# Decoder layer, one core: front and self-attention with laid-out inputs and fp32 scores in four row groups

**Trace summary.** How to read it: one execution, slowest core, us unless ns; L and a number is a source line. 1 busy time by engine, 2 the same in 40 slices (tenths; PEclk the granted TensorE clock), 3 DMA queues, 4 the chain that set the end, 5 groups by cost and what they waited for, 6 DMA issues and landing times.

```text
span 331.9 us, 4633 instructions
## 1 busy us (share of the span) xinstructions
PE 293.3 (88%) x1613; PEld 186.0 (56%) x1613; DVE 198.4 (60%) x385; ACT 160.7 (48%) x337; POOL 96.3 (29%) x129
## 2 busy tenths in 40 slices
PE   3799598699999999889998999999998799978882
PEld 2244344256546556556775666665777467646661
DVE  6081123053346535587868766776746768966694
ACT  2325212035547465646655676666443424543571
POOL 6800000400000001154755444454453435301011
PEclk9858756589999999989999999999999979999997
DMA  6859999800600000079000000000000000000010
GB/s 205 235 155 159 276 160 164 236 1 18 202 1 3 3 1 0 2 112 129 2 0 1 2 0 2 0 0 2 0 1 2 0 1 2 1 2 0 0 34 33
DMA packets 23271, 17.81 MB, mean 54 GB/s; under 512 B 10888, under 2 KB 19280, under 8 KB 23248
## 3 DMA queue, kind: packets, MB, share of 16 engines
q1 hardware_dynamic: 18912, 15.42, 19.4%
q0 software_dynamic: 4336, 2.10, 4.6%
HBM read 16.40 MB, written 2.62 MB: 57 GB/s over the span
## 4 chain that ended last, share of the span: by engine, by line
PE 53%; DVE 20%; DMA 8%; SPq 7%; ACT 6%; issue 4%; POOL 0%; POOLq 0%; ACTq 0%
DVE xrcp L1451 6%; PE ps L894 5%; DMA head_scratch<-dlo 5%; PE ps L828 4%; PE ps L844 4%; ACT QA L1221 3%; PE ps L624 3%; DVE xs L1494 3%; PE ps L845 3%; PE ps L941 3%; PE ps L650 3%; PE ps L663 2%; DVE xmneg L1433 2%; DMA wckv<-in_L_xattn_w_kc_kv 2%; PE ps L756 2%
## 5 line engine op out<-in xcount | busy, mean ns | idle before, releaser
L1229 ACT ACTIVATE probs<-ps 128x512 f32<-128x512 f32 x64 | 38.3, 598 | 49.8 <-PE ps L872 49.2
L1433 DVE TENSOR_REDUCE xmneg<-ps 128x1 f32<-128x512 f32 x64 | 42.7, 685 | 15.9 <-PE ps L845 15.8
L1399 DVE TENSOR_REDUCE mneg<-ps 128x2 f32<-128x512 f32 x32 | 22.0, 690 | 50.3 <-PE ps L624 50.1
L527 POOL TENSOR_TENSOR psums<-psums,probs 128x512 f32<-128x512 f32 x30 | 38.7, 1291 | 17.0 <-ACT probs L1229 15.4
L844 PE MATMUL ps<-KA,QA 128*128 128x512 f32 x64 | 31.4, 491 | 7.8 <-DVE xmneg L1433 7.0
L523 POOL TENSOR_TENSOR psums<-probs 128x512 f32<-128x512 f32 x15 | 19.2, 1279 | 49.6 <-ACT probs L1229 49.6
L486 POOL TENSOR_TENSOR rstd<-mv,eps_col 128x1 f32<-128x1 f32 x12 | 2.6, 218 | 103.2 <-DVE mv L1380 103.0
L894 PE MATMUL ps<-probs,kv_dup 128*64 128x256 f32 x256 | 32.4, 396 | 0.0
L1451 DVE RECIPROCAL xrcp<-ps 128x256 f32<-128x256 f32 x16 | 28.1, 1756 | 4.1 <-PE ps L881 3.6
L1221 ACT ACTIVATE QA<-ps 64x256 fp32r<-64x256 f32 x64 | 24.2, 378 | 11.2 <-PE ps L828 10.0
L1426 DVE TENSOR_TENSOR QB<-ps,QA 64x256 fp32r<-64x256 f32 x32 | 13.5, 421 | 23.1 <-ACT QA L1221 22.6
(11 more groups left out here) (188 smaller groups left out, 539.5 us busy)
## 6 DMA issues: line engine op xcount, KB each, us to landing
wq<-in_L_xattn_Wq SPq DMA_DIRECT2D x4, 512.0 KB, 4.3
wo<-in_L_xattn_Wo SPq DMA_DIRECT2D x4, 512.0 KB, 6.3
wcq<-in_L_xattn_w_kc_q SPq DMA_DIRECT2D x4, 384.0 KB, 4.3
head_scratch<-dhi SPq DMA_DIRECT2D x4, 256.0 KB
head_scratch<-dlo SPq DMA_DIRECT2D x4, 256.0 KB
KS<-head_scratch SPq DMA_DIRECT2D x4, 256.0 KB, 7.2
QS<-head_scratch SPq DMA_DIRECT2D x4, 256.0 KB, 8.1
x_nat<-in_x SPq DMA_DIRECT2D x1, 512.0 KB, 4.3
```

Of the source, the lines that this page charges most:

```text
L527: g.tensor_tensor(psums[:, s, :], psums[:, s, :], probs[:, s, kc, :], ALU.add).then_inc(xadd_sb, 1)
L1229: a.activation(probs[:, n % 2, kc, :], ps[:, 2 + u % 2, :], ACT.Exp).then_inc(xexp_sb, 1)
L1433: v.tensor_reduce(xmneg[:, n % 4, qt, hh:hh + 1], ps[:, u % 2, :], AX.X, ALU.max, negate=True).then_inc(xmax_sb, 1)
```

**Old kernel.**

| | us |
|---|---|
| median of 2 runs | 336.84 (331.91 to 341.76) |
| the profiled execution, its own time | 333.69 |
| its span in the profile | 331.9 |
| PE busy, of the span | 293.3 (88%) |
| DVE busy | 198.4 (60%) |
| ACT busy | 160.7 (48%) |
| POOL busy | 96.3 (29%) |
| moved by DMA | 17.81 MB, 23271 packets |

**Computes.**

```python
# self-attention: latent (64) projections, 16 heads of 16 values;
# heads 0-7 of q and k are plain, heads 8-15 are the same 128 values rotated
q_lat = x @ Wq_down.T + bq_down;  kv_lat = x @ Wkv_down.T + bkv_down
q_half = q_lat @ Wq_up.T + bq_up; q = concat([q_half, rotary(q_half)], -1)
k_half = kv_lat @ Wk_up.T + bk_up; k = concat([k_half, rotary(k_half)], -1)
v = kv_lat @ Wv_up.T + bv_up
x = layernorm(x + (softmax(q k^T / 4) v) @ Wo.T + bo)
# cross-attention on ctx (2, 512, 64), 16 heads; per head
#   q_r = ((x Wq^T) w_kc_q) W_qr ;  k_r = rope(ctx) W_kr ;  out = (attn rope(ctx)) w_kc_kv^T Wo^T
x = layernorm(x + xattn(x, ctx))
# mixture of experts: 8 experts, top 2, bf16, and one shared expert in fp32
x = layernorm(x + moe(x))
```

**Modification.** All inputs are laid out and packed ahead of the launch (`packed_inputs`): transposed x and weights, padded heads, rotary tables, identity. Each head has 17 rows (one for the negated maximum, sixteen of values) at a row group of 32, four heads to one tile `QK`. Scores are plain fp32 matmuls at row groups 0 to 3; in a round two heads make maxima scores and two heads of an earlier group make exponential scores. The negated maxima are transposed from a padded tile and added into `QK` by DVE. The weight chain is multiplied from the right, in columns of 64. `head_scratch`, the stacks, and the transposes of the weights are gone. The order of work of cross-attention and of the experts is otherwise the same.

```diff
-            sp.dma_start(x_nat[:], x_rows).then_inc(ld_x, 16)
...
-                    sp.dma_start(scratch[half, kq, :, 0:HD, :], dhi[:, kq, half, :].bitcast(F32)).then_inc(scratch_w[half], 16)
...
-                        sp.dma_start(dst[:, slots, :].bitcast(F32), src).then_inc(stack_ld[half], 16)
...
-                    sp.dma_start(QS[r0:r0 + 2, h // 2, b * SEQ:(b + 1) * SEQ].bitcast(F32),
-                                 mT[2 * hh:2 * hh + 2, i % 2, :].bitcast(F32)).then_inc(m_ld[i], 16)
...
+            sp.dma_start(f1_sb[:], f1).then_inc(ld_f1, 16)
+            sp.dma_start(f1b_sb[:].rearrange("p c t -> p (c t)"), f1b).then_inc(ld_f1b, 16)
+            sp.dma_start(f3_sb[:], f3).then_inc(ld_f3, 16)
+            for g in range(4):
+                sp.dma_start(wa_sb[:, g, :], wa[g]).then_inc(ld_wa[g], 16)
+                sp.dma_start(wb_sb[:, g, :], wb[g]).then_inc(ld_wb[g], 16)
+                sp.dma_start(wu_sb[:, g, :], wu[g]).then_inc(ld_wu[g], 16)
+                sp.dma_start(wm_sb[:, g, :], wm[g]).then_inc(ld_wm[g], 16)
+                if g == 2:
+                    sp.dma_start(x_nat[:].rearrange("p t d -> p (t d)"), x_rows).then_inc(ld_x, 16)
+                    sp.dma_start(WoPT[:].rearrange("p g d -> p (g d)"), wo_pad).then_inc(ld_wop, 16)
...
+            pool.dma_start(kvb_sb[:].rearrange("p j c -> p (j c)"), kvb).then_inc(ld_kv, 16)
...
+            act.dma_start(f2_sb[:], f2).then_inc(ld_f2, 16)
...
+            def scores(r):
+                with_max, with_exp = r < 2 * NGRP, r >= 3
+                if with_max:
+                    i = r // 2
+                    b, gg = i // NG, i % NG
...
+                    if r >= 1:
+                        pe.wait_ge(max_sb, r)
+                if with_exp:
+                    i2 = (r - 3) // 2
+                    b2, g2 = i2 // NG, i2 % NG
+                    pe.wait_ge(qm_sb, i2 + 1)
...
+                    if r >= 4:
+                        pe.wait_ge(exp_sb, r - 3)
                 for s in range(2):
+                    if with_max:
+                        for k, j in enumerate(max_heads(r)):
+                            rows = slice(32 * j, 32 * j + KR)
+                            mx = pe.matmul(ps[:, k, s * SEQ:(s + 1) * SEQ],
+                                           QK[rows, 1, gg, b * SEQ + s * P:b * SEQ + (s + 1) * P],
+                                           QK[rows, 0, gg, b * SEQ:(b + 1) * SEQ], start=True, stop=True,
+                                           tile_position=(32 * j, 0))
+                    if with_exp:
+                        for k, j in enumerate(exp_heads(r)):
+                            rows = slice(32 * j, 32 * j + KR)
+                            ex = pe.matmul(ps[:, 2 + k, s * SEQ:(s + 1) * SEQ],
+                                           QK[rows, 0, g2, b2 * SEQ + s * P:b2 * SEQ + (s + 1) * P],
+                                           QK[rows, 1, g2, b2 * SEQ:(b2 + 1) * SEQ], start=True, stop=True,
+                                           tile_position=(32 * j, 0))
...
+            for r in range(NROUND):
+                if r % 2 == 0 and 2 <= r <= 2 * NGRP:
+                    maxima_T(r // 2 - 1)
+                scores(r)
...
+                if r % 2 == 0 and 2 <= r <= 2 * NPAIR + 2:
+                    chain_am(r // 2 - 1)
+                if r % 2 == 1 and 3 <= r <= 2 * NPAIR + 1:
+                    chain_bu((r - 3) // 2)
+                if r % 2 == 1 and r >= 5:
+                    attn_pv((r - 5) // 2)
+                if r % 2 == 0 and r >= 6:
+                    attn_sum((r - 6) // 2)
...
+                v.tensor_reduce(mpad[:, i % 2, :, h0:h0 + 2, 0],
+                                ps[:, 0:2, :].rearrange("p j (t k) -> p t j k", t=2), AX.X, ALU.max,
+                                negate=True).then_inc(max_sb, 1)
...
+                v.tensor_tensor(QK[:, 1, gg, c], QK[:, 1, gg, c], ps[:, 7, 0:SEQ], ALU.add).then_inc(qm_sb, 1)
...
+                v.reciprocal(rcp[:, i % 2, :], ps[:, 4, SEQ:2 * SEQ]).then_inc(rcp_sb, 1)
...
+                a.activation(probs[:, i % 2, 2 * half:2 * half + 2, :], ps[:, 2:4, :], ACT.Exp, scale=0.25).then_inc(exp_sb, 1)
...
+                g.tensor_tensor(CN[:, gg, c], CT[:, gg, c], rcp[:, i % 2, :], ALU.mult).then_inc(cn_sb, 1)
...
-                    if n in (6, 7, 8, 9) and r % 2 == 0:
-                        expert_weights(2 * (n - 6) + r // 2)
-                    if n == NE + 2:
-                        shared_weights(r)
```

More of the change, by code:

```diff
@@ L33 @@
 HD = 16
-NQUAD = NH // 4
+NG = NH // 4
 NPAIR = NH // 2
@@ L142, in decoder_layer @@
+        cosT = f2_sb[:, F2_C:F2_C + SEQ]
+        sinT = f2_sb[:, F2_S:F2_S + SEQ]
+        bv_row = f3_sb[:, F3_BV:F3_BV + D]
+        bo_row = f3_sb[:, F3_BO:F3_BO + D]
+        kv_raw = kvb_sb[:, 0:2 * NKC, :]
+        kvc_sb = kvb_sb[:, 2 * NKC:3 * NKC, :]
+        kvs_sb = kvb_sb[:, 3 * NKC:4 * NKC, :]
         late = ExitStack()
-        ctxn = sb("ctxn", [P, NPAIR, T], scope=late)
+        w13T = sb("w13T", [P, NE, 2, 2, P], BF16, scope=late)
+        w2T = sb("w2T", [P, NE, D], BF16, scope=late)
@@ L145, in decoder_layer @@
+        sh_sb = sb("sh_sb", [P, SH_N], scope=late)
+        sb("over_QK", [P, 2 * NG * T - NE * 2 * P - NE * P - SH_N], scope=late)
         x2 = sb("x2", [P, NT, D], scope=late)
@@ L213, in decoder_layer @@
         up_ps = sem("up_ps")
-        half_sb = sem("half_sb")
-        rot_tmp = sem("rot_tmp")
-        rot_sb = sem("rot_sb")
+        k_sb = sem("k_sb")
+        q_sb = sem("q_sb")
+        rot_a = sem("rot_a")
+        rot_b = [sem(f"rot_b{b}") for b in range(2)]
+        rot_sb = [sem(f"rot_sb{b}") for b in range(2)]
         v_ps = sem("v_ps")
@@ L219, in decoder_layer @@
         v_init = sem("v_init")
[L220 to L223, removed]
         max_ps = sem("max_ps")
         max_sb = sem("max_sb")
-        mhi_sb = sem("mhi_sb")
-        msplit_sb = sem("msplit_sb")
         mT_ps = sem("mT_ps")
-        mT_sb = sem("mT_sb")
-        m_ld = [sem(f"m_ld{i}") for i in range(NGRP)]
+        qm_sb = sem("qm_sb")
         exp_ps = sem("exp_ps")
@@ new lines, in _ @@
+            rotate_products(1)
+            c1 = slice(SEQ, 2 * SEQ)
+            for kq in range(2):
+                g.tensor_tensor(rot2[:, kq, 0, :], QK[:, kq, 1, c1], sinT, ALU.mult)
+                ins = g.tensor_tensor(rot2[:, kq, 1, :], QK[:, kq, 0, c1], sinT, ALU.mult)
+            ins.then_inc(rot_b[1], 1)
+            pool.wait_ge(rot_b[1], 1)
+            pool.wait_ge(rot_a, 2)
+            g.tensor_tensor(QK[:, :, 2, c1], rot1[:, :, 0, :], rot2[:, :, 0, :], ALU.subtract).then_inc(rot_sb[1], 1)
@@ L488, in reciprocal_root @@
                 g.tensor_tensor(rstd[:, k, t, 1:2], rstd[:, k, t, 0:1], mhalf[:], ALU.pow).then_inc(rstd_sb[k], 1)
-            pool.wait_ge(consts, 8)
+            pool.wait_ge(consts, 4)
+            for i in range(5):
+                attn_normed(i)
             for t in range(2):
                 reciprocal_root(0, t)
-            pool.wait_ge(M_out, NPAIR)
-            pool.wait_ge(U_out, NPAIR)
+            for i in range(5, 7):
+                attn_normed(i)
             def blank_maxima(n):
@@ L577, in _ @@
-            pe.wait_ge(ld_up, 48)
-            pe.transpose(ps[:, 3, 0:P], wu_nat[:], ident[:])
-            for c in range(2):
-                mm = pe.transpose(ps[0:DC, 3, P + c * P:2 * P + c * P], wv_nat[:, c, :], ident[:])
-            mm.then_inc(wu_ps, 1)
-            pe.wait_ge(wd_sb, 1)
-            pe.wait_ge(xT_act, 1)
-            pe.wait_ge(xT_dve, 1)
-            for c in range(2):
-                mm = pe.matmul(bank(6), WdT[:, c, :], xT[:, c, :], start=(c == 0), stop=(c == 1))
-            mm.then_inc(lat_ps, 1)
@@ L590, in _ @@
-            pe.wait_ge(wu_sb, 2)
-            pe.wait_ge(lat_sb, 1)
-            for kq in range(2):
-                rows = slice(DC * kq, DC * kq + DC)
-                pe.matmul(bank(2 * kq), WuT[rows, :], lat[rows, :], start=True, stop=True).then_inc(up_ps, 1)
-                for s in range(2):
-                    mm = pe.matmul(ps[DC * s:DC * s + DC, 2 * kq + 1, :], WuT[rows, DC * (1 - s):DC * (1 - s) + DC],
-                                   lat[rows, :], start=True, stop=True)
-                mm.then_inc(up_ps, 1)
@@ L628, in attn_maxT, with latents, halves @@
-            def attn_maxT(i):
-                pe.wait_ge(msplit_sb, i + 1)
-                pe.wait_ge(WoT_out, sum(1 for k in range(min(PRE + 4 * i + 6, STEPS * NPAIR)) if k % STEPS == 1))
+            def latents(b):
+                xT = (xT0, f1b_sb)[b]
+                for c in range(2):
+                    mm = pe.matmul(ps[:, 2 + b, 0:SEQ], WdT[:, c, :], xT[:, c, :], start=(c == 0), stop=(c == 1))
+                mm.then_inc(lat_ps, 1)
+            def halves(b):
+                pe.wait_ge(lat_sb, b + 1)
+                for gg in range(2):
+                    for kq in range(2):
+                        rows = slice(DC * kq, DC * kq + DC)
```

(211 more changed lines are left out.)

939 lines of the change are left out of this document (291 added, 648 removed).

**Effect.** The edit saved 11.6% of the run time.

| | before | after |
|---|---|---|
| median, us | 336.23 (331.8 to 350.25, 10 runs) | 295.99 (294.26 to 299.26, 11 runs) |
| ratio, 95% interval | | 0.8842 [0.8786, 0.8897] |
| profiled execution: its own time; span | 333.69; 331.9 | 294.56; 292.7 |
| first score matmul | 65.0 | 11.0 |
| first query of cross-attention | 132.7 | 98.7 |

The ratio leaves disturbed executions out. The change is faster by 11.6%, where 281 us, 16% under the median of 336, was forecast.

A forecast was written before the change was run, and what follows sets the result against it. The prediction took the kernel, where the change acts, as bound first by data, then by TensorE's order of work. Cross-attention starting 53 to 54 us earlier, the rest nearly even: 333.7 - 54 + 1 = 281 us, range 267 to 296.

The forecast's parts named there:

- First scores at 12 to 13 us: Front: three large inputs, some 1.7 MB at 205 to 235 GB/s, land about 10 us in; 52 us off the path.
- The four row groups overlap: Score rounds on PE: if row groups overlap as column groups do, a round's eight score matmuls cost about 1.1 us.
- Seven us for two rounds: Score rounds: DVE about 6.2 us and PE about 6.8 us per two rounds; with handovers 7 us.
- twice 689 ns less a little: DVE per two rounds: two maxima over 1,024 columns, within a DVE total of about 6.2 us.
- 66 us for the 19 rounds: Rounds between first scores and cross-attention: 66 us in all, so cross-attention starts near 79 us instead of 132.7.
- The sum: Whole kernel: 333.7 - 54 + 1 = 281 us.
- The rest gains 1 to 2 us, and late weights cost some: Gone expert and shared weight transposes and a lighter self-attention tail give 1 to 2 us; late-landing weights lose some.
- The cadence of 8.8 us: Units after the rounds: their 8.8 us cadence was claimed to stay.
- The strongest way to the other side: Rounds: row groups don't overlap, eight matmuls take 4.2 us, giving back 50 us; with late weights, slower clock, near 335 us.

**Why the prediction was right about the front and wrong about the rounds.**

The main cause of the 40 us gained is the front. The first scores start at 11.0 us instead of 65.0, since the heads no longer go through device memory and the weights no longer stand in front of them. With the front's inputs issued behind the weights the first scores came 22 us later and the time rose by about 21 us, so this start passes to the end almost in full; for the whole 54 us that is inferred from this shift and from the spans. What was missed lies behind the front: the rounds of scores and weight chain took 87.7 us and not 66, and some 17 us of that is TensorE at half clock.

- **First scores at 12 to 13 us.** Nearly right: 11.0. The transfer rate was taken too low, 205 to 235 GB/s from the kernel before, whose packets hold 0.8 KB in the mean; the large packed inputs, with 3.1 KB to a packet, ran at about 400 to 430 GB/s.
- **The four row groups overlap.** Right: eight score matmuls of 17 rows in 1.08 us at full clock, 1.1 us forecast. With all of them at row group 0 eight took 7.1 us at half clock, and the kernel 401.56 us. The Trainium skill, "TensorE: Matmul & The Clock Gate", section "Part 3: Packing small matmuls — row/col tiling", gives a measured 3.07 times for four row tiles of 32 rows and 512 columns. The trace agrees in kind, with a somewhat larger factor for 17 rows and 256 columns: eight matmuls took 2.02 us in four row groups and 7.1 us in one, both at 1.2 GHz, which is 3.5 times.
- **Seven us for two rounds.** Nearly right at full clock: 7.35 us, over the 19 rounds some 3 us too little. It is TensorE that is full, 40.0 us busy from 40 to 80 us, and not VectorE (DVE), whose maxima over 1,024 columns took 1,195 ns, where twice 689 ns less a little was summed, and whose reciprocal took 1,757 ns.
- **66 us for the 19 rounds.** This is the step that failed. They took 87.7 us (11.0 to 98.7). The sum multiplied a full-clock pair by the number of rounds and gave the clock no term; a slower clock was named only in the way to the other side, without a price of its own. In fact TensorE ran at 1.2 GHz from 18.7 to 39.4 us and from 83.7 to 100.2 us, 36.3 us of busy time. The same groups take about 1.9 times as long there as at 2.4 GHz, so I estimate that 17 us are lost. Without them the stage would take some 71 us, about what the stage between the same two marks took before (67.7 us): the rounds themselves gained nothing. The profile before had shown the clock at 0.71 over its first 65 us. TensorE was busy for 49.8 of them, but the chain of waits, which consists there mostly of transfers and their issue, holds only 9.3 us of its work, so the slow clock cost little. With the data waits gone, TensorE's work is the chain, and there the slow clock costs time.
- **The test of it.** With six plain matmuls of 128 rows and 256 columns added from 20 us on, the clock was back at about 23 us instead of 39, the second stretch was gone, and the kernel took 284.06 us, 12 us less. With the same six over 17 rows the clock stayed low until about 46 us, the second stretch was there, and the kernel took 302.12 us. TensorE was busy without a gap in both from 13 to 40 us, so in this place the rows of six matmuls made the difference, and not a gap. The test shows that the clock is worth this much here; it doesn't show why the second stretch went, which holds 6.6 of the 10 us by which the first query came earlier. The Trainium skill, "TensorE: Matmul & The Clock Gate", section "Part 1: The HAM clock gate", says that "activity releases the throttle". By that rule the trace agrees where 128 rows were added; where 17 rows were added it does not, if activity means busy time, for the engine was busy throughout and stayed at 1.2 GHz for 34 us.
- **The rest gains 1 to 2 us, and late weights cost some.** The sum took the two together as a loss of 1 us. Measured: 194.0 us instead of 199.2, a gain of 5.2. The cadence of 8.8 us did not stay: it fell from 8.83 us (maxima reductions at 195.71, 204.55 and 213.38 us in the chain of waits) to 8.44 (158.47, 166.92, 175.35) where the expert transposes had been, 2.3 us over six units. The first units, up to the maxima reduction at 177.43 us before and 140.57 after, took 2.8 us less; the tail of self-attention that lies in them may be the reason, which wasn't tested. The late weights cost nothing: after 11 us no transfer stands in the chain up to the first query, and with the weights of the chain loaded ahead of the first scores the rounds took 90.3 us, no less, with the clock low there too.
- **The strongest way to the other side** (row groups in turn, 335 us) did not happen. Forced, by putting every score matmul at row group 0, it costs 105 us, far more than the 50 us I gave it: the clock was then at half speed from about 13 to 173 us as well.

Together: 54.0 us from the front, 5.2 from the rest, minus 20.0 given back in between, is 39.2 of 331.9 us. Against the forecast the front was 1 to 2 us better, the rounds 21.7 us worse and the rest 6 us better, so two smaller errors hid part of the large one. The median, 296.0 us, is 15 us above the 281 forecast and at the very top of the range, with five of the eleven executions above it; with the six dense matmuls added the kernel is 3 us from 281, but by way of a second stretch that went for no known reason.

Open: the six dense matmuls near 20 us also removed the second stretch at 1.2 GHz, over 50 us later, although the work and the 0.6 us wait ahead of it were unchanged. Filling that later place alone, with repeated scores in the last three rounds and three dense matmuls, gave at most some 5 us, and its interval overlaps that of the kernel without it. Open too is what lets the clock fall: in the trace of the changed kernel it fell at 18.7 us, behind a wait of 2.1 us, and in those with dense or 17-row matmuls added at 12 to 13 us, ahead of anything added.

**What to carry to other kernels.**

When a change takes the waits for data away, read the granted clock of the stretches that come onto the path, and give the sum a term for it: here some 17 us, the largest error of the sum. Put small matmuls into all four row groups at once: in one row group the kernel took 105 us more, with the clock at half speed for 160 us. A few dense matmuls whose result nobody reads can pay in a start that is thin (12 us here), but the same number over 17 rows only cost time (6 us). Put the inputs that start the chain ahead of the weights in the queue: 22 us of delay there cost about 21 us at the end.

**What was not expected of the hardware.**

- The clock stayed at 1.2 GHz while TensorE was busy without a gap: with all scores at one row group from 40 to 172 us, with six 17-row matmuls added from 13 to about 46 us.
- In these traces the row of the granted clock can't be trusted ahead of its first change. It shows 1.0 from the start, yet the first latents of the kernel after, at 5.25 us, took about 0.94 us each (timeline below), where two such fp32 matmuls of 256 columns took 1.03 us together at full clock in the kernel before. From 8.7 us on the four of 64 rows take 1.14 us together, as the same four do at 12.07 us.

```profile
5.25 2.07 PE L416 MATMUL ps<-f_sb 128*128 128x256 f32 x4 [5.25 <-DMA f_sb<-in_f]
7.12 1.68 PE L416 MATMUL ps<-f1b_sb,f_sb 128*128 128x256 f32 x4
8.73 1.14 PE L425 MATMUL ps<-lat,f_sb 64*128 64x256 f32 x8
```

- The large packed inputs moved at about 400 to 430 GB/s from 4 to 26 us, with all 16 DMA engines busy (share 1.0), where the many small pieces before had reached 201 GB/s in the mean of the front at a share of 0.86. The mean packet grew from 0.8 to 3.1 KB; whether that alone makes the rate was not tested.
